# Router logits as a fifth role of the scaled attention, and the newest slot's statistics first on VectorE

## The chip, the cores and the metric

The kernel runs on one core of a Trainium2 chip. The time is that of one execution on the device, in microseconds (us). A core has TensorE (PE in the profile, with its weight loads as PEld), VectorE (DVE), ScalarE (ACT), GpSimd (POOL) and SyncE (SP), each with a queue of its own that runs in order, and DMA queues.

## What is computed

A two-layer transformer on 2048 tokens (16 blocks of 128) of width 256, all in fp32. Layer 0: causal attention, a mixture of experts weighted by inputs, then a layer with scaled attention, a gate and a top-2 router. Layer 1: rotary attention, cross attention, and a second mixture. The change touches the third part of layer 0:

```python
q, k, v = (src @ w for w in (q_w, k_w, v_w))            # 16 heads of 16
scores = einsum(q, k) / 4 * (sigmoid(einsum(q, scale_w)) * 2)[..., None]
out = softmax(scores) @ v
attn = out * sigmoid(out @ gate_w + gate_b) @ out_w
x = _ln(src + attn, n1_g, n1_b)                          # rows "xr"
logits = xr @ moe_gate_w + moe_gate_b                    # 8 experts
top_v, top_i = top_k(logits, 2)
wts = softmax(top_v); chosen = max(top_i)
hh = gelu(_ln(xr @ W1 + B1, G, Bt))
sel = ((hh @ W2 + B2) * rsc + xr)[chosen]
y = _ln(x + sel * sum(wts), n2_g, n2_b)
```

and a layer norm of the residual sum follows.

## The kernel before

The program is a row of blocks with a barrier of all engines between them; within a block each engine has its own instruction list, and semaphores (`wait_ge`, `then_inc`) tie them. The order on every engine is written out by hand.

**Scaled attention.** `attention([SCALED], ...)` walks over the 16 token blocks in a software pipeline of four roles. In step i, role `p` (projection to q, k, v) works on block i, `a` (scores and exponentials) on i-1, `c` (transposes of the probabilities and the weighted sums) on i-2, and `l` (gate, output product, residual, layer norm) on i-3; 19 steps in all. `attention_pe`, `attention_act`, `attention_dve` and `attention_pool` say what each engine does in a step. Names that matter later: `att` (normalised output of the heads, DVE L700), the gate product (`gatew`, PE L514), `gz` and `gth` (gate before and after tanh; DVE L630, ACT L582), `gated` (DVE L636), the query and key product (PE L482, read by DVE L650), `oT` (ACT L602), and `xo`, the normalised rows of a block (POOL L765). SyncE stores `xo` to `xr_dram` (L384). PSUM bank 1 is `VB`: half of it takes the value product, and all of it the transposes of `qhigh`.

**Routing.** `routing` first loads all rows back from `xr_dram` into `rows` (SyncE, L1081, four DMAs). For each of four groups of blocks PE transposes them (L1161), ScalarE copies them out of PSUM (L1150), PE multiplies by `wlog` (L1070), and VectorE adds the bias into `lg` (L1087). Meanwhile GpSimd copies `x2` (tile `kept`) into the other half of `rows` (L1172). VectorE then goes through a chain of small instructions (top 2, ranks, positions), and GpSimd scatters the rows to DRAM by expert with 16 indirect DMAs (L1180).

**Slots.** `slots` handles 23 tiles of 128 rows, each of one expert, again with four roles: `x` (transposes of the rows), `a` (first product, then its statistics on VectorE, `rs1` on GpSimd, `shift1` on VectorE, `hn` on ScalarE), `c` (gelu, second product, `res` and its statistics, `rs2`) and `d` (`ng`, `w3`, its statistics, `rs3`, `z`, and an indirect DMA to the rows' places). GpSimd also prepares `w1`, `xw` and `xpb` for `c`. Five turns of a hardware loop hold four slots each, with three steps before and three behind. The order before on VectorE was `d` up to its statistics, `a`'s statistics, then `z`, `shift1`, `res`; on GpSimd `w1`, `xw`, `xpb`, `rs3`, `rs1`, the DMA, `rs2`.

Of the kernel before, what the change touches and what calls it, by code (L numbers as in the profile page):

```python
# [25 lines left out]
F32 = mybir.dt.float32  # L26
# [4 lines left out]
ALU = mybir.AluOpType  # L31
# [46 lines left out]
def attention_steps(stages, step):  # L78

    for i in range(NB * len(stages) + 3):  # L80
        step(*(at(stages, i - back) for back in range(4)))


def program(nc, t, out):
    ctx = ExitStack()
    with ctx:
# [134 lines left out]
        r_step = sem("r_step")  # L221
        r_exp = sem("r_exp")
# [103 lines left out]
        def attention(stages, kept, prefetch):  # L326
# [9 lines left out]
            xT = sb("xT", [P, KT + 1, P])  # L336

# [86 lines left out]
            def attention_pe(pe):  # L424
# [5 lines left out]
                def step(p, a, c, l):  # L430
                    if a:
# [7 lines left out]
                        pe.wait_ge(high_kept, 2 * a.n + 2)  # L439
                        transposes(VB, heads(qhigh), NG, qkT_made)  # L440
# [49 lines left out]
                    if a:  # L490
                        scores(a, 2)
                    if p:
# [56 lines left out]
            def attention_act(act):  # L549
# [7 lines left out]
                def step(p, a, c, l):  # L557
# [16 lines left out]
                    if p:  # L574
# [3 lines left out]
                        act.copy(xT[:, 0:n, :], VB[:, 0:n * P]).then_inc(xT_kept, 1)  # L578
                    if l and l.stage == SCALED:
# [33 lines left out]
            def attention_dve(dve):  # L613
                def step(p, a, c, l):
# [130 lines left out]
            def attention_pool(pool):  # L745
                def step(p, a, c, l):
# [13 lines left out]
                    if l and l.stage == SCALED:  # L760
# [3 lines left out]
                        wait(pool, x_stored[l.p], stored(l))  # L764
                        pool.tensor_tensor(xo[l.p][:], tmpb[:, D:2 * D], n1b[:], ALU.add).then_inc(ln_done, 1)  # L765

                for i in range(NB * len(stages) + 3):
                    step(*(at(stages, i - back) for back in range(4)))
# [274 lines left out]
        def routing(posu, meta, se, x2):  # L1043
# [6 lines left out]
            xinT = [sb(f"r_xinT_{i}", [P, KT, GB * P]) for i in range(2)]  # L1050
            lg = sb("lg", [P, NB, E])
# [13 lines left out]
            def logits(pe, g):  # L1065
                pe.wait_ge(r_xT_kept, (g + 1) * KT)
                wait(pe, r_logit_kept, g - 1)
                for b in range(GB):
                    for k in range(KT):
                        ins = pe.matmul(bank[4 + g % 2][:, b * E:(b + 1) * E], xinT[g % 2][:, k, b * P:(b + 1) * P], wlog[:, k, :],  # L1070
                                        start=k == 0, stop=k == KT - 1)
                ins.then_inc(r_logit_made, 1)

            down = descend[:].unsqueeze(1).broadcast_to([P, NB, E])

            with nc.Block() as block:
# [7 lines left out]
                def _(dve):  # L1084
                    for g in range(NGR):
                        dve.wait_ge(r_logit_made, g + 1)
                        dve.tensor_tensor(lg[:, g * GB:(g + 1) * GB, :], bank[4 + g % 2][:, 0:GB * E].rearrange("p (b e) -> p b e", b=GB),  # L1087
                                          blog[:].unsqueeze(1).broadcast_to([P, GB, E]), ALU.add).then_inc(r_logit_kept, 1)
                    dve.wait_ge(r_logit_kept, NGR)
# [8 lines left out]
                    link(dve.tensor_reduce(v1[:], lg[:], AX.X, ALU.max))  # L1098
                    link(dve.tensor_tensor(eq[:], lg[:], over(v1), ALU.is_equal))
# [3 lines left out]
                    link(dve.scalar_tensor_tensor(flat(lg2), flat(hit), -BIG, flat(lg), ALU.mult, ALU.add))  # L1103
# [41 lines left out]
                def _(act):  # L1145
                    for g in range(NGR):
# [648 lines left out]
```

## Time and profile before

| what | us |
|---|---|
| median of 3 runs | 1676.02 |
| lowest, highest | 1672.72, 1676.49 |
| the profiled execution | 1680.01 |
| its span | 1678.2 |
| PE, DVE busy in it | 1488.6, 1198.6 |
| ACT, POOL busy in it | 789.1, 423.7 |

The scaled attention ends at about 833 us of the span, routing at about 893, and the slots at about 1059. A row of the timeline gives start, duration, engine, line, operation, the tiles written and read, and in brackets how long the engine had been idle and who ended that. The idle time of an engine off the chain costs nothing.

### The profile page before, as it was taken

The page shows a single profiled execution, that of the slowest core. Times are in us where ns is not written, and L with a number is a line of the kernel's source. Part 1 is how long each engine was busy: PE and PEld are TensorE (multiplying, and loading weights), DVE is VectorE, ACT ScalarE, POOL GpSimd, SP SyncE. Part 2 cuts the span into 40 slices and gives each one's busy share as a digit, 9 for nine tenths or more (in the row PEclk, how much of TensorE's full clock was granted, in tenths as well). Part 3 has the DMA queues.
Part 4 walks back from the last instruction along what each step waited for, and adds up shares of the span by engine and source line. Part 5 has one row for each costly group of instructions (what it writes and reads, how often), then busy time and mean ns, then how long its engine had stood idle before and what let it go on. Part 6 is the DMA issues. An engine that isn't in the chain of part 4 may idle for free. (4 is left out here: it accounts for less than half of the span.)

```text
span 1678.2 us, 29974 instructions
## 1 busy us (share of the span) xinstructions
PE 1488.6 (89%) x9738; PEld 1121.7 (67%) x9761; DVE 1198.6 (71%) x2550; ACT 789.1 (47%) x2075; POOL 423.7 (25%) x523
## 2 busy tenths in 40 slices
PE   6999989999999969999545888599999999769997
PEld 4666679988998946666443544366667777558886
DVE  4888864555455668888423777599999999677777
ACT  4677731222112147777312343476677777423332
POOL 2222131112020022222324777121222222340000
PEclk9999989999999989999757999799999999879999
DMA  5330010000000040000112211200001000000000
GB/s 174 125 115 15 1 52 26 25 12 25 12 25 13 0 201 11 11 11 11 50 71 84 62 59 42 110 20 20 20 30 30 21 20 11 1 1 1 13 14 26
DMA packets 37252, 65.81 MB, mean 39 GB/s; under 512 B 8068, under 2 KB 26501, under 8 KB 36364
## 3 DMA queue, kind: packets, MB, share of 16 engines
q1 hardware_dynamic: 33164, 51.82, 9.4%
q0 software_dynamic: 3968, 12.48, 2.0%
q8 instruction: 64, 1.05, 0.3%
q14 instruction: 56, 0.46, 0.1%
HBM read 45.54 MB, written 19.66 MB: 39 GB/s over the span
## 5 line engine op out<-in xcount | busy, mean ns | idle before, releaser
L554 ACT ACTIVATE probs<-bank,negmax 128x128 f32<-128x128 f32 x1024 | 289.1, 386 | 75.6 <-DVE negmax L712 75.6
L754 POOL TENSOR_TENSOR qlow<-qk,qhigh 128x512 fp32r<-128x512 f32 x64 | 82.2, 1284 | 539.9 <-ACT qhigh L598 539.9
L944 ACT ACTIVATE hid_high<-bank 128x512 fp32r<-128x512 f32 x128 | 76.7, 599 | 273.7 <-PE bank L899 273.7
L974 DVE SCALAR_TENSOR_TENSOR hid_low<-bank,hid_high 128x512 fp32r<-128x512 f32 x128 | 87.6, 689 | 140.1 <-ACT hid_high L944 137.6
L712 DVE TENSOR_REDUCE negmax<-bank 128x4 f32<-128x512 f32 x256 | 171.0, 683 | 12.7 <-PE bank L528 12.6
L708 DVE COPY probsT<-bank 128x512 f32<-128x512 f32 x256 | 169.6, 684 | 14.0 <-PE bank L427 12.2
L427 PE MATMUL bank<-ident,probs 128*128 128x128 f32 x1024 | 150.3, 280 | 0.0
L913 PE MATMUL bank<-wb_high,hid_high 128*128 128x256 f32 x512 | 144.3, 282 | 0.0
L915 PE MATMUL bank<-wb_high,hid_low 128*128 128x256 f32 x512 | 144.2, 282 | 0.0
L914 PE MATMUL bank<-wb_low,hid_high 128*128 128x256 f32 x512 | 144.1, 281 | 0.0
L527 PE MATMUL bank<-kdiag,qhT 128*128 128x512 f32 x256 | 129.7, 507 | 1.5 <-ACT probs L554 1.2
L427 PEld LDWEIGHTS bank<-ident,probs 128*128 128x128 f32 x1024 | 111.5, 141 | 25.4 <-issue 23.8
L543 PEld LDWEIGHTS bank<-probsT,v 128*32 128x32 f32 x2048 | 43.1, 108 | 89.6 <-issue 57.4
L543 PE MATMUL bank<-probsT,v 128*32 128x128 f32 x2048 | 99.1, 283 | 2.8 <-DVE probsT L708 0.8
L897 PE MATMUL bank<-xT_high,wa_high 128*128 128x512 f32 x256 | 101.2, 395 | 0.0
L528 PE MATMUL bank<-kdiag,qlT 128*128 128x512 f32 x256 | 101.0, 395 | 0.0
L898 PE MATMUL bank<-xT_low,wa_high 128*128 128x512 f32 x256 | 101.0, 395 | 0.0
L899 PE MATMUL bank<-xT_high,wa_low 128*128 128x512 f32 x256 | 101.0, 394 | 0.0
L482 PE MATMUL bank<-wqkv,xT 128*128 128x512 f32 x192 | 95.8, 623 | 4.3 <-ACT xT L578 4.3
L914 PEld LDWEIGHTS bank<-wb_low,hid_high 128*128 128x128 f32 x512 | 96.5, 188 | 1.3
L913 PEld LDWEIGHTS bank<-wb_high,hid_high 128*128 128x128 f32 x512 | 96.4, 188 | 1.3
L915 PEld LDWEIGHTS bank<-wb_high,hid_low 128*128 128x128 f32 x512 | 96.4, 188 | 0.0
(272 smaller groups left out, 3452.7 us busy)
## 6 DMA issues: line engine op xcount, KB each, us to landing
routed_dram<-fill POOLq DMA_DIRECT2D x1, 5934.0 KB, 21.0
t_row<-routed_dram SPq DMA_DIRECT2D x23, 258.0 KB
w_raw<-in_wa SPq DMA_DIRECT2D x8, 512.0 KB, 3.2
w_raw<-in_wb SPq DMA_DIRECT2D x8, 512.0 KB, 3.2
wa<-in_wa SPq DMA_DIRECT2D x1, 4096.0 KB, 12.1
wb<-in_wb SPq DMA_DIRECT2D x1, 4096.0 KB, 22.2
x<-x_dram SPq DMA_DIRECT2D x32, 128.0 KB, 2.1
wqkv<-in_wqkv SPq DMA_DIRECT2D x1, 2304.0 KB, 8.4
```

The costliest lines, as they stand in the source:

```text
L427: ins = pe.transpose(dst[:, k * P:(k + 1) * P], src_of(k), ident[:])
L527: pe.matmul(s[:], qhT[:, g, :], kdiag[:, g], start=a.stage != CAUSAL, stop=False)
L528: pe.matmul(s[:], qlT[:, g, :], kdiag[:, g], start=False, stop=True).then_inc(s_made, 1)
L543: ins = pe.matmul(OTB[HP * r:HP * (r + 1), g * P:(g + 1) * P], v[c.p][:, HG * g + r, :], probsT[g % 2][:, r, :], start=True, stop=True, sk ...
L554: ins = act.activation(probs[g][:, r, :], SB[g % 2][:, r * P:(r + 1) * P], ACT.Exp, bias=negmax[:, g, r:r + 1])
L708: dve.tensor_copy(probsT[g % 2][:].rearrange("p r q -> p (r q)"), PTB[g % 2][:]).then_inc(probsT_kept, 1)
L712: dve.tensor_reduce(negmax[:, g, :], SB[g % 2][:].rearrange("p (r k) -> p r k", r=HG), AX.X, ALU.max, negate=True).then_inc(max_kept, 1)
L897: pe.matmul(z[:], wah[u][:, k, w], xTh[:, k, cols(g)], start=k == 0, stop=False)
L898: pe.matmul(z[:], wah[u][:, k, w], xTl[:, k, cols(g)], start=False, stop=False)
L913: pe.matmul(o, hidh[i % 2][:, c, w], wbh[u][:, c, :], start=c == 0, stop=False)
L914: pe.matmul(o, hidh[i % 2][:, c, w], wbl[u][:, c, :], start=False, stop=False)
L915: ins = pe.matmul(o, hidl[i % 2][:, c, w], wbh[u][:, c, :], start=False, stop=c == HC - 1)
```

## The change

Three things move. The scaled attention gets a fifth role `d`, on block i-4, and so a 20th step: PE transposes `xo` of that block straight from SBUF into the free half of `VB`, ScalarE copies it to `xrT`, PE multiplies it by `wlog`, and ScalarE copies the 8 columns into `lg`. Routing keeps only one VectorE addition of the bias for all 16 blocks (`lgb`); the rows are still loaded for the scatter, and GpSimd now waits for them. In the slot loop `a` comes first on VectorE and on GpSimd.

```diff
@@ attention_pe
+                        if a.stage == SCALED:
+                            wait(pe, r_logit_kept, a.b - 3)
                         transposes(VB, heads(qhigh), NG, qkT_made)
...
                         product(l, gatew, gate_made)
+                    if d and d.stage == SCALED:
+                        pe.wait_ge(ln_done, d.n + 1)
+                        pe.wait_ge(qT_kept, 2 * min(d.n + 4, NB * SCALED + NB) - 1)
+                        wait(pe, r_logit_kept, d.b)
+                        transposes(VB[:, D:2 * D], lambda k: xo[d.p][:, k * P:(k + 1) * P], KT, r_xT_made)
...
                         scores(a, 2)
+                    if d and d.stage == SCALED:
+                        pe.wait_ge(r_xT_kept, d.b + 1)
+                        for k in range(KT):
+                            ins = pe.matmul(VB[:, D:D + E], xrT[:, k, :], wlog[:, k, :], start=k == 0, stop=k == KT - 1)
+                        ins.then_inc(r_logit_made, 1)
@@ attention_act
                         act.copy(xT[:, 0:n, :], VB[:, 0:n * P]).then_inc(xT_kept, 1)
+                    if d and d.stage == SCALED:
+                        act.wait_ge(r_xT_made, d.b + 1)
+                        act.copy(xrT[:].rearrange("p k n -> p (k n)"), VB[:, D:2 * D]).then_inc(r_xT_kept, 1)
...
                         act.copy(oT[:], OTB[:]).then_inc(oT_kept, 1)
+                    if d and d.stage == SCALED:
+                        act.wait_ge(r_logit_made, d.b + 1)
+                        if p:
+                            act.wait_ge(qkv_made, 2 * p.n + 2)
+                        act.copy(lg[:, d.b, :], VB[:, D:D + E]).then_inc(r_logit_kept, 1)
@@ attention_pool
+                        wait(pool, r_xT_made, l.b - 1)
                         pool.tensor_tensor(xo[l.p][:], tmpb[:, D:2 * D], n1b[:], ALU.add).then_inc(ln_done, 1)
@@ routing, vector
-                    for g in range(NGR):
-                        dve.wait_ge(r_logit_made, g + 1)
-                        dve.tensor_tensor(lg[:, g * GB:(g + 1) * GB, :], bank[4 + g % 2][:, 0:GB * E].rearrange("p (b e) -> p b e", b=GB),
-                                          blog[:].unsqueeze(1).broadcast_to([P, GB, E]), ALU.add).then_inc(r_logit_kept, 1)
-                    dve.wait_ge(r_logit_kept, NGR)
+                    dve.tensor_tensor(lgb[:], lg[:], blog[:].unsqueeze(1).broadcast_to([P, NB, E]), ALU.add).then_inc(r_biased, 1)
+                    dve.wait_ge(r_biased, 1)
@@ routing, scalar and tensor: transposes, copies and logits() removed
@@ routing, gpsimd
                     pool.wait_ge(x2_copied, 1)
+                    for g in range(NGR):
+                        pool.wait_ge(r_loaded[g], 16)
                     pool.wait_ge(row_meta, 1)
```

In the attention, PE's rows of one full step around the gate product, in the program before (`kept` is the input of `p`):

```order
L427 MATMUL bank7<-ident,probs_1_1 128x128 x4
L514 MATMUL bank3<-gatew,attT_1 128x256 x2
L427 MATMUL bank1<-ident,kept 128x128 x2
L527 MATMUL bank4<-kdiag_1,qhT_1 128x512
L528 MATMUL bank4<-kdiag_1,qlT_1 128x512
```

and in the changed one, the same place:

```order
L430 MATMUL bank7<-ident,probs_1_1 128x128 x4
L529 MATMUL bank3<-gatew,attT_1 128x256 x2
L430 MATMUL bank1<-ident,xo_1_1 128x128 x2
L430 MATMUL bank1<-ident,kept 128x128 x2
L542 MATMUL bank4<-kdiag_1,qhT_1 128x512
```

Two transposes of `xo` stand between the gate product and those of `kept`. The logit matmuls stand further down, between the third group of scores and the value product.

In the slot loop, GpSimd's rows of one slot before:

```order
L1249 TENSOR_SCALAR t_w1<-t_row_1 128x1
L1252 TENSOR_SCALAR t_xw<-t_row_1,t_w1 128x256
L1254 TENSOR_TENSOR t_xpb<-t_row_1,n2b 128x256
L1259 TENSOR_TENSOR t_rs_2<-t_var_2,minus_half 128x1
L1264 TENSOR_TENSOR t_rs_0<-t_var_0,minus_half 128x1
L1270 DMA x3_dram<-t_z_0,t_token_0 2048x256
L1276 TENSOR_TENSOR t_rs_1<-t_var_1,minus_half 128x1
```

and after (`t_rs_0` is `rs1`, `t_rs_1` is `rs2`, `t_rs_2` is `rs3`):

```order
L1245 TENSOR_TENSOR t_rs_0<-t_var_0,minus_half 128x1
L1252 TENSOR_SCALAR t_w1<-t_row_1 128x1
L1255 TENSOR_SCALAR t_xw<-t_row_1,t_w1 128x256
L1257 TENSOR_TENSOR t_xpb<-t_row_1,n2b 128x256
L1262 TENSOR_TENSOR t_rs_2<-t_var_2,minus_half 128x1
L1268 DMA x3_dram<-t_z_0,t_token_0 2048x256
L1274 TENSOR_TENSOR t_rs_1<-t_var_1,minus_half 128x1
```

`rs1` went from behind `rs3` to ahead of `w1`. VectorE's rows of one slot before:

```order
L1369 SCALAR_TENSOR_TENSOR t_ng<-t_res,t_mv_1,n2g 128x256
L1371 SCALAR_TENSOR_TENSOR t_w3<-t_ng,t_rs_1,t_xpb 128x256
L1372 BN_STATS t_st_2<-t_w3 128x6
L1361 BN_AGGR t_mv_2<-t_st_2 128x2
L1374 TENSOR_SCALAR t_var_2<-t_mv_2 128x1
L1379 BN_STATS t_st_0<-bank0 128x6
L1361 BN_AGGR t_mv_0<-t_st_0 128x2
L1381 TENSOR_SCALAR t_var_0<-t_mv_0 128x1
L1391 TENSOR_SCALAR t_z_0<-t_w3,t_mv_2,t_rs_2 128x256
L1396 SCALAR_TENSOR_TENSOR t_shift1<-t_mv_0,t_rs_0 128x1
L1402 SCALAR_TENSOR_TENSOR t_res<-bank5,t_rw,t_xw 128x256
```

and after:

```order
L1367 BN_STATS t_st_0<-bank0 128x6
L1359 BN_AGGR t_mv_0<-t_st_0 128x2
L1369 TENSOR_SCALAR t_var_0<-t_mv_0 128x1
L1374 SCALAR_TENSOR_TENSOR t_ng<-t_res,t_mv_1,n2g 128x256
L1376 SCALAR_TENSOR_TENSOR t_w3<-t_ng,t_rs_1,t_xpb 128x256
L1381 SCALAR_TENSOR_TENSOR t_shift1<-t_mv_0,t_rs_0 128x1
L1384 BN_STATS t_st_2<-t_w3 128x6
L1359 BN_AGGR t_mv_2<-t_st_2 128x2
L1386 TENSOR_SCALAR t_var_2<-t_mv_2 128x1
L1396 TENSOR_SCALAR t_z_0<-t_w3,t_mv_2,t_rs_2 128x256
L1402 SCALAR_TENSOR_TENSOR t_res<-bank5,t_rw,t_xw 128x256
```

The three instructions of `a` went ahead of `ng`, and `shift1` ahead of the statistics of `w3`; the order of the rest is the same.

## Rows read from the trace of the kernel before

**Rows 1.** Windows: stretch, length, busy us (count) of PE, PEld, DVE, ACT, POOL; PEclk, DMA, GB/s.

```profile
643.00:802.00 159.00, 150.82 (x1134) 106.70 (x1133) 140.86 (x301) 116.78 (x350) 48.24 (x61) 1.00 0.03 11
...
833.00:869.00 36.00, 21.55 (x100) 21.16 (x100) 9.64 (x38) 4.90 (x9) 4.21 (x4) 0.50 0.18 59
```

**Rows 2.** Waits, 640 to 800 us: total us, times, longest.

```profile
DVE tmpa L650 <- PE bank L482: 13.5, 12, 1.1
...
PEld bank L427 <- DVE att L700: 10.5, 12, 0.9
```

**Rows 3.** Timeline of one attention step: start, us, engine, line, operation, idle before.

```profile
722.19 0.73 POOL L765 TENSOR_TENSOR xo<-tmpb,n1b 128x256 f32<-128x256 f32 x1
...
723.27 0.36 PEld L427 LDWEIGHTS bank<-ident,kept 128*128 128x128 f32 x2
...
724.44 0.42 ACT L582 ACTIVATE gth<-gz 128x256 f32<-128x256 f32 x1 [0.16 <-DVE gz L630]
...
731.45 0.59 ACT L602 COPY oT<-bank 128x512 f32<-128x512 f32 x1 [0.98 <-PE bank L543]
...
732.09 0.66 PE L427 MATMUL bank<-ident,oT 128*128 128x128 f32 x4
...
733.50 0.25 DVE L695 RECIPROCAL rden<-bank 128x16 f32<-128x16 f32 x1
...
735.42 0.73 POOL L765 TENSOR_TENSOR xo<-tmpb,n1b 128x256 f32<-128x256 f32 x1
```

**Rows 4.** Timeline of routing, from the attention's last rows on.

```profile
829.95 0.72 POOL L765 TENSOR_TENSOR xo<-tmpb,n1b 128x256 f32<-128x256 f32 x1
832.88 3.05 SPq L1081 DMA_DIRECT2D rows<-xr_dram  x4
832.91 3.60 POOL L1172 COPY rows<-kept 128x4096 f32<-128x4096 f32 x1 [2.24 <-POOLq L792]
...
850.86 6.95 PEld L1070 LDWEIGHTS bank<-wlog,r_xinT 128*128 128x128 f32 x32
...
857.94 0.19 DVE L1087 TENSOR_TENSOR lg<-bank,blog 128x32 f32<-128x32 f32 x1 [3.22 <-PE bank L1070]
...
868.54 1.11 POOL L1180 DMA_INDIRECT routed_dram<-rows,posu  x1 [31.71 <-DVE rows L1138]
```

**Rows 5.** Single lines and tile `xr_dram`: duration ns min/median/max; landing of its DMAs.

```profile
L680 DVE TENSOR_TENSOR kparts<-qk,kparts x64: 414/1166/1489, 18.3 to 1431.5; 128x256 fp32r<-128x256 f32 x64
...
L1592 DVE TENSOR_TENSOR f_hid_low<-f_hid,f_hid_high x40: 691/693/12649, 1467.6 to 1666.1; 128x512 fp32r<-128x512 f32 x40
...
L1371 DVE SCALAR_TENSOR_TENSOR t_w<-t_ng,t_rs,t_xpb x23: 483/641/660, 911.1 to 1050.7; 128x256 f32<-128x256 f32 x23
...
DMA to landing us min/median/max: 1.7/1.7/6.6
```

**Rows 6.** Timeline of one slot.

```profile
961.33 0.48 DVE L1369 SCALAR_TENSOR_TENSOR t_ng<-t_res,t_mv,n2g 128x256 f32<-128x256 f32 x1 [0.69 <-POOL t_rs L1276]
...
963.42 0.70 DVE L1379 BATCH_NORM_STATS2 t_st<-bank 128x6 f32<-128x512 f32 x1
...
964.69 0.41 DVE L1391 TENSOR_SCALAR t_z<-t_w,t_mv,t_rs 128x256 f32<-128x256 f32 x1
964.73 0.55 POOL L1264 TENSOR_TENSOR t_rs<-t_var,minus_half 128x1 f32<-128x1 f32 x1 [0.60 <-DVE t_var L1381]
...
965.52 0.48 DVE L1402 SCALAR_TENSOR_TENSOR t_res<-bank,t_rw,t_xw 128x256 f32<-128x256 f32 x1
...
967.64 0.24 POOL L1249 TENSOR_SCALAR t_w<-t_row 128x1 f32<-128x1 f32 x1
967.67 0.48 DVE L1369 SCALAR_TENSOR_TENSOR t_ng<-t_res,t_mv,n2g 128x256 f32<-128x256 f32 x1 [0.69 <-POOL t_rs L1276]
...
969.00 0.72 POOL L1254 TENSOR_TENSOR t_xpb<-t_row,n2b 128x256 f32<-128x256 f32 x1
...
969.90 0.57 POOL L1259 TENSOR_TENSOR t_rs<-t_var,minus_half 128x1 f32<-128x1 f32 x1 [0.18 <-DVE t_var L1374]
```

More of the change, by code:

```diff
@@ L78, in attention_steps @@
 def attention_steps(stages, step):
-    for i in range(NB * len(stages) + 3):
-        step(*(at(stages, i - back) for back in range(4)))
+    for i in range(NB * len(stages) + (4 if SCALED in stages else 3)):
+        step(*(at(stages, i - back) for back in range(5)))
 def program(nc, t, out):
@@ L323, in program, with attention @@
         start.close()
-        def attention(stages, kept, prefetch):
+        def attention(stages, kept, prefetch, lg=None):
             scope = ExitStack()
@@ L336, in attention @@
             xT = sb("xT", [P, KT + 1, P])
+            if stages[0] == SCALED:
+                xrT = sb("xrT", [P, KT, P])
             qk = sb("qk", [P, 2, H, DK])
@@ L764, in step @@
                         wait(pool, x_stored[l.p], stored(l))
+                        wait(pool, r_xT_made, l.b - 1)
                         pool.tensor_tensor(xo[l.p][:], tmpb[:, D:2 * D], n1b[:], ALU.add).then_inc(ln_done, 1)
                 for i in range(NB * len(stages) + 3):
-                    step(*(at(stages, i - back) for back in range(4)))
+                    step(*(at(stages, i - back) for back in range(5)))
                     if stages[0] == CAUSAL and i == 4:
@@ L1049, in routing @@
             rows = sb("rows", [P, NB, ROW])
-            xinT = [sb(f"r_xinT_{i}", [P, KT, GB * P]) for i in range(2)]
-            lg = sb("lg", [P, NB, E])
+            lgb = sb("lgb", [P, NB, E])
             def row(name, shape=(NB, E)):
@@ L1145, in _ @@
                 def _(act):
-                    for g in range(NGR):
-                        for k in range(KT):
-                            act.wait_ge(r_xT_made, g * KT + k + 1)
-                            wait(act, r_logit_made, g - 1)
-                            act.copy(xinT[g % 2][:, k, :], bank[2 * (g % 2) + k][:]).then_inc(r_xT_kept, 1)
                     act.wait_ge(r_step, R_DIFF)
@@ L1155, in _ @@
                 def _(pe):
-                    for g in range(NGR):
-                        pe.wait_ge(r_loaded[g], 16)
-                        wait(pe, r_xT_kept, (g - 1) * KT)
-                        for k in range(KT):
-                            for b in range(GB):
-                                ins = pe.transpose(bank[2 * (g % 2) + k][:, b * P:(b + 1) * P], rows[:, g * GB + b, k * P:(k + 1) * P], ident[:])
-                            ins.then_inc(r_xT_made, 1)
-                        if g:
-                            logits(pe, g - 1)
-                    logits(pe, NGR - 1)
                     pe.wait_ge(r_step, R_ONEHOT)
@@ L1242, in step @@
                     def step(x, a, c, d):
+                        if a:
+                            n, i, turn = a
+                            pool.wait_ge(t_h, n * 3 + 3)
+                            wait(pool, t_hn, n)
+                            pool.tensor_tensor(rs1[:], var1[:], minus_half[:, 0:1], ALU.pow).then_inc(t_rs1, 1)
                         if c:
@@ L1706, in program @@
                 se = scope.enter_context(nc.sbuf_tensor("se", [P, SLOTS], I32))
[L1707 to L1708 removed]
+                lg = scope.enter_context(nc.sbuf_tensor("lg", [P, NB, E], F32))
+                attention([SCALED], kept, [(wa[:], t["wa1"]), (wb[:], t["wb1"])], lg)
+                routing(posu, meta, se, kept, lg)
                 slots(se, wa, wb)
```

58 lines of the change are left out of this document (23 added, 35 removed).

## The prediction

> **What bounds the kernel now.** I read the windows by stage first, to see where the engines that the change touches stand idle, then the waits of the scaled attention, then the timelines of one attention step, of the routing block and of one slot.
>
> The windows [rows 1] show two very different stages. In the scaled attention TensorE is busy 150.8 of 159 us at full clock. In the first part of the routing block, 833 to 869 us, the granted clock is 0.50 (the 1.2 GHz level), TensorE has 21.6 us of work, VectorE 9.6 us, and nothing else runs beside them: this stretch is a chain.
>
> In the attention a step takes 13.2 us (`xo` starts at 722.19 and at 735.42 [rows 3]) and two engines hand it to each other. The waits [rows 2] say that once a step VectorE waits 1.1 us for TensorE's query and key product (L650), and TensorE 0.9 us for VectorE's `att` (L700). These are their only real gaps, so the loop is: `att` done, a stretch of unbroken TensorE work to the end of that product, a stretch of unbroken VectorE work from L650 to the next `att`, together the 13.2 us. Whatever is put on TensorE between its transposes of `att` and the end of the product lengthens the step; what is put elsewhere has slack until it becomes late for one of these two stretches.
>
> In routing [rows 4] the block starts at 832.88; the rows come back from DRAM, PE's last 32 loads for the logits take 6.95 us, the last bias addition starts at 857.94, and the first scatter DMA at 868.54. So 10.6 us lie from the last addition to the scatter, and 25.1 us before it serve the logits.
>
> In the slot loop [rows 6] a slot takes 967.67 - 961.33 = 6.34 us. VectorE is nearly always busy, but `ng` (L1369) waits 0.69 us for GpSimd's `rs2`.
>
> **The routing block.** Its 32 transposes, eight ScalarE copies, 32 logit matmuls and the wait for the rows go. What is late next is not the logits but VectorE's port. The new addition `lgb` has two SBUF inputs (before, one came from PSUM) and now starts with the block, when GpSimd starts its copy of `x2` into `rows`, 3.60 us long [rows 4]. Three rows show what such a meeting costs [rows 5]: L680, two SBUF inputs, takes 1.166 us beside GpSimd's subtraction and 0.414 at best; L1592, also two SBUF inputs, takes 0.69 us and once 12.65, while GpSimd ran weights through without a pause; and L1371 0.641 instead of 0.483. So I let the addition start when the copy ends. If VectorE should be first at the start, the comparison two instructions later is caught instead, which is the same within 0.6 us. The way from block start to first scatter is then 3.6 + 10.6 + 0.1 (128 columns for 32) = 14.3 us, against 868.54 - 832.88 = 35.7 before: **minus 21.3 us**. The rows needed by the scatter were issued in the first 3.1 us of the block [rows 4] and took at most 6.6 us to land [rows 5], so they are there by about 9.7 and the new GpSimd waits for them cost nothing. The bounds: without the collision the way is 10.8 us and the gain 24.9; with it, nothing worse than the copy's 3.6 us can come of it, since GpSimd has no longer work there.
>
> The Trainium skill ("SBUF — State Buffer", Who interferes with whom) says that a VectorE instruction with two SBUF inputs contends with a GpSimd instruction that reads SBUF, and that the second to start is blocked fully. By that rule the sum is the 21.3; by a reading that the two only share bandwidth it would be nearer 24.9.
>
> **The attention.** Per block of tokens TensorE gets two transposes of `xo` and two matmuls on 8 columns, ScalarE a copy of 256 columns and one of 8.
>
> The transposes stand after the gate product, inside TensorE's stretch. Their `ln_done` is early enough: GpSimd's `xo` ends at 722.92 and the load for the next transposes starts at 723.27 [rows 3]. A short load costs 0.11 us at full clock (at half clock 32 take 6.95 us [rows 4], 0.217 each). So the two transposes cost between 0.22 us and the 0.36 us that the two of `kept` show [rows 3]; the logit matmuls, four loads, cost 0.43. They lie in VectorE's stretch. Behind them wait the value product, the last two weighted sums, ScalarE's `oT` copy and the transposes of `oT`, whose end VectorE needs for its reciprocal at 733.50; `oT` is copied from 731.45, 0.59 us, and the four transposes take 0.66 [rows 3], which makes 732.75 and leaves some 0.7 us of slack. 0.43 fits.
>
> On ScalarE the 8-column copy has no row; it lies between nothing and the 0.42 us of `gth`; I take 0.2, since a copy of so few columns is nearer to an instruction's fixed part. Queued behind it are the value copy and the third group of exponentials. ScalarE is then 0.6 us late (0.43 + 0.2), gives back half of it in its idle time before the `attT` copy, and meets the copy of `xrT` (0.4) before `gth`. `gth` (724.44, with 0.16 idle before it) comes about 0.3 late, `gated` and PE's transposes of it with it, just ahead of the query and key product. TensorE's own 0.22 lies under the same 0.3. I take **0.3 us a step**; the lower bound is 0.22, the upper one all added work, 0.36 + 0.43 on TensorE and 0.4 + 0.2 on ScalarE, 1.4. Twelve full steps give 3.6. The three draining steps have the same pattern at less load: 0.9. A 20th step is new: after the last `xo` (829.95 + 0.72) come transposes, copy, four loads, copy, some 0.5 + 0.4 + 0.9 + 0.2 and four handovers, 2.6 us to the end, where the store and the barrier took 2.2: 0.5. Sum **plus 5.1 us** (bounds 3 and 23).
>
> **The slot loop.** Moved, none added. VectorE takes the statistics of the newest slot first, so `rs2` is computed under them and the 0.69 us wait of `ng` goes. But GpSimd takes `rs1` ahead of `w1`, `xw`, `xpb`, and `rs3` stays behind these three. The new chain, from [rows 6]: statistics to `rs1` start 964.73 - 963.42 = 1.31; `rs1` 0.55; `w1` and `xw` to `xpb` 969.00 - 967.64 = 1.36; `xpb` 0.72; `rs3` 0.57 and 0.03 to hand over; `z` 0.41; `res` to the next slot's first instruction 967.67 - 0.69 - 965.52 = 1.46. That is 6.41 us, against 6.34: VectorE waits for `rs3` at `z`, about 0.9 us, in place of `rs2` at `ng`. The indirect DMA moves later with `z`; `rs2` behind it is still done about when `ng` comes up. SyncE's loads wait for `w3`, which comes earlier in the new order.
>
> Added to it: `ng` and `w3`, both with two SBUF inputs, now run just when GpSimd wants to start `rs1` and `w1`. L1371 shows 0.16 us of such a meeting; in the new order `ng` (0.48 us) follows the statistics directly and starts about 0.14 us ahead of `rs1` (an estimate from the gaps of [rows 6]), so it could hold `rs1` for 0.34. I take 0.2: 6.61 us, 20 x 0.27 = 5.4, and 0.6 for the longer drain. **Plus 6.0 us**, bounds plus 1.4 (no meeting) and plus 18.4 (second rival). PE's clock does not change this: its stretches have slack there.
>
> **Sum.** -21.3 + 5.1 + 6.0 = -10.2 us. The profiled execution took 1680.0 us (span 1678.2) and would go to 1669.8; the median of the three runs is 1676.0, 4.0 lower, so I predict **1665.8**.
>
> **The rivals.** First, *the wait really goes*: if `rs3` is early enough (the three GpSimd steps shorter, or overlapped), a slot takes 6.34 - 0.69 = 5.65 us, -13.8, and the kernel 1646. For it speaks that the 0.69 is VectorE's longest wait in a slot; against it that GpSimd's in-order queue puts 1.36 + 0.72 us between `rs1` and `rs3`, `rs3` another 0.57, and no row is shorter.
>
> Second, *the port drags in every slot*: `ng` holds `rs1` its full 0.34, `w3` then comes behind `rs1` and holds `w1` for 0.48, and all of it is on the new chain: 6.41 + 0.34 + 0.48 = 7.23 us, 17.8 and 0.6 for the drain, total +2.2, 1678. For it: [rows 5]. Against: the `rs` and `w1` tiles are 128x1 and may be read in a moment, and L1371 lost only 0.16 us beside an `xw` of 256 columns. The rule of full blocking on the page of the Trainium skill named above, taken literally, gives this result.
>
> Third, *routing is not held*: 24.9, total -13.8, 1662. L1592's 12.65 us speaks against it.
>
> Fourth, on the other side, *the attention pays all*: the copies on ScalarE push `gth` and the gated transposes, and each waits for the next, so that TensorE's 0.65 and ScalarE's 0.6 all land on the step: 16 x 1.25 + 0.5 = 20.5, total +5.2, 1681. It makes the kernel slower as soon as a step grows by more than (21.3 - 6.0 - 0.5) / 16 = 0.93 us. For it: TensorE's stretch has no gap. Against: [rows 2] show one real gap a step on each side, and the four pieces fall on different sides of it.
>
> **How the numbers follow.** Forecast 0.58, wait goes 0.09, routing not held 0.10, port drags 0.14, attention pays all 0.06, other losses 0.03. About 0.3%, 5 us, is what can be told from no change. Faster by more holds in the first three: 0.76, a little off for the forecast's upper tail. Within 0.3%: the drag and that tail, 0.16. Slower: 0.08. The range reaches to the drag above, 1678, and to light attention (3), no meeting in the slots (1.4) and unheld routing below: 1676.0 - 20.5, 1655; the first rival and the slower cases, 0.18, stay out.
>
> **What would show it.** In the changed profile: VectorE's first addition in routing 3 us longer than 0.3, or a gap of GpSimd's copy; the first scatter some 14.3 us after the block's first DMA; the attention step 13.5 us long, with `gth` later; the slot step near 6.6, with the wait in front of `z` (for `rs3`) and none in front of `ng`; `rs1` longer than 0.55. The prediction is wrong if a slot is under 6.2 or over 6.9 us, if an attention step grows by more than 0.6, or if the scatter starts before 12 us.

## The result, and the profile after

| | before | after |
|---|---|---|
| median of the runs, us | 1676.18 (4 runs) | 1665.61 (4 runs) |
| lowest, highest | 1672.72, 1676.49 | 1664.64, 1668.18 |
| profiled execution, its span | 1680.01, 1678.2 | 1664.84, 1663.0 |

The ratio is 0.9944, 95% interval 0.9926 to 0.9962: the change makes the kernel about 10 us faster (6 to 12). The two profiled executions differ by 15.2 us, more than the medians. The stages tell where:

| stage | how read | before | after | difference | predicted |
|---|---|---|---|---|---|
| up to the first `xo` | start of `xo` | | | -2.0 | 0 |
| attention, first to last `xo` | starts of `xo` | 187.07 | 190.00 | +2.9 | +4.6 |
| last `xo` ended to routing's first DMA | | 2.21 | 2.71 | +0.5 | +0.5 |
| routing's first DMA to first scatter | | 35.66 | 14.20 | -21.5 | -21.3 |
| scatter to the first slot's statistics | | 33.09 | 33.02 | -0.1 | 0 |
| statistics to the next stage's first DMA | | 157.56 | 164.46 | +6.9 | +6.0 |
| behind the slots | rest of the span | | | -2.0 | 0 |

The terms of the change sum to -11.3 us, and the 4.0 us in stages that it doesn't touch are the difference of two single executions.

**The attention step.** Timeline of the changed kernel, one step (start, us, engine, line, operation, idle before). It answers to [rows 3].

```profile
706.38 0.42 DVE L723 TENSOR_TENSOR att<-bank,rden 128x256 f32<-128x256 f32 x1
...
708.02 0.74 POOL L789 TENSOR_TENSOR xo<-tmpb,n1b 128x256 f32<-128x256 f32 x1
...
709.10 0.36 PEld L430 LDWEIGHTS bank<-ident,xo 128*128 128x128 f32 x2
...
709.43 0.25 PEld L430 LDWEIGHTS bank<-ident,kept 128*128 128x128 f32 x2
709.64 0.19 PEld L542 LDWEIGHTS bank<-kdiag,qhT 128*128 128x128 f32 x1
...
710.49 0.43 ACT L600 ACTIVATE gth<-gz 128x256 f32<-128x256 f32 x1
...
715.61 0.64 PEld L505 LDWEIGHTS bank<-wlog,xrT 128*128 128x128 f32 x4
...
718.43 0.17 ACT L625 COPY lg<-bank 128x8 f32<-128x8 f32 x1
...
719.82 0.42 DVE L723 TENSOR_TENSOR att<-bank,rden 128x256 f32<-128x256 f32 x1
...
721.46 0.73 POOL L789 TENSOR_TENSOR xo<-tmpb,n1b 128x256 f32<-128x256 f32 x1
```

A step takes 13.43 us (mean of twelve; one is 708.02 to 721.46) where it took 13.22 [rows 3]. These are two more rows of the same step in the kernel before:

```profile
720.56 0.42 DVE L700 TENSOR_TENSOR att<-bank,rden 128x256 f32<-128x256 f32 x1
...
723.60 0.19 PEld L527 LDWEIGHTS bank<-kdiag,qhT 128*128 128x128 f32 x1
```

They show where the step grew. From `att` to the load behind the gate product it is 2.71 us before (720.56 to 723.27, `kept`) and 2.72 in the changed kernel (706.38 to 709.10, `xo`). From `att` to the load behind the transposes of `kept` it is 3.04 before (to 723.60) and 3.26 in the changed kernel (to 709.64). The 0.22 us come in at the two new transposes. `gth` has no idle time ahead of it any more, and starts 4.11 us behind `att` (710.49) for 3.88 (724.44), later by the same 0.2. The logit matmuls stand behind the query and key product. The waits of 643 to 802 us answer to [rows 2] (total us, times, longest):

```profile
DVE tmpa L673 <- PE bank L492: 13.6, 12, 1.1
...
PEld bank L430 <- DVE att L723: 5.0, 12, 0.4
```

VectorE still waits 1.1 us a step for TensorE's product; TensorE's wait for `att` has shrunk from 0.9 to 0.4.

**Routing.** The same view answers to [rows 4]:

```profile
834.30 2.03 SPq L1095 DMA_DIRECT2D rows<-xr_dram  x4
834.33 3.60 POOL L1168 COPY rows<-kept 128x4096 f32<-128x4096 f32 x1 [2.73 <-POOLq L816]
834.34 3.73 DVE L1099 TENSOR_TENSOR lgb<-lg,blog 128x128 f32<-128x128 f32 x1 [4.34 <-PEq L816]
...
848.50 1.11 POOL L1178 DMA_INDIRECT routed_dram<-rows,posu  x1 [10.26 <-DVE rows L1149]
```

The addition starts 0.01 us after GpSimd's copy, and ends 0.14 us after it: 3.73 us for 128 columns. The scatter starts 14.20 us after the block's first DMA. The four loads of the rows are issued in 2.03 us, and each landed within 7.3 us of its issue.

**The slots.** One slot of the changed kernel, answering to [rows 6]:

```profile
952.14 0.48 DVE L1374 SCALAR_TENSOR_TENSOR t_ng<-t_res,t_mv,n2g 128x256 f32<-128x256 f32 x1
952.19 0.84 POOL L1245 TENSOR_TENSOR t_rs<-t_var,minus_half 128x1 f32<-128x1 f32 x1
...
953.02 0.24 POOL L1252 TENSOR_SCALAR t_w<-t_row 128x1 f32<-128x1 f32 x1
...
953.47 0.94 POOL L1255 TENSOR_SCALAR t_xw<-t_row,t_w 128x256 f32<-128x256 f32 x1 [0.20 <-POOL t_w L1252]
...
954.38 0.72 POOL L1257 TENSOR_TENSOR t_xpb<-t_row,n2b 128x256 f32<-128x256 f32 x1
955.06 0.56 POOL L1262 TENSOR_TENSOR t_rs<-t_var,minus_half 128x1 f32<-128x1 f32 x1
955.66 0.41 DVE L1396 TENSOR_SCALAR t_z<-t_w,t_mv,t_rs 128x256 f32<-128x256 f32 x1 [1.41 <-POOL t_rs L1262]
...
958.65 0.48 DVE L1374 SCALAR_TENSOR_TENSOR t_ng<-t_res,t_mv,n2g 128x256 f32<-128x256 f32 x1
```

From `ng` to `ng` it is 6.51 us here; over 20 slots, by the starts of the newest slot's statistics (892.09 to 1023.29), 6.56, where it was 6.34 [rows 6]. GpSimd works from `rs1` to `rs3` with no gap but the 0.20 us that `xw` waits for GpSimd's own `w1`, and VectorE waits for `rs3` in front of `z`. Nothing waits in front of `ng`. The single lines of the changed kernel (duration ns min/median/max) answer to [rows 5]:

```profile
L1245 POOL TENSOR_TENSOR t_rs<-t_var,minus_half x23: 543/751/839, 882.8 to 1024.6; 128x1 f32<-128x1 f32 x23
...
L1376 DVE SCALAR_TENSOR_TENSOR t_w<-t_ng,t_rs,t_xpb x23: 483/485/572, 893.8 to 1037.4; 128x256 f32<-128x256 f32 x23
```

`rs1` took 0.55 us [rows 6]; beside `ng` it takes 0.54, 0.75 or 0.84. `w3`, which took 0.64 beside `xw` [rows 5], is back at 0.48. The waits of the slots (881 to 1046 us) say the same in one line:

```profile
DVE t_z L1396 <- POOL t_rs L1262: 28.2, 23, 1.5
```

The slots of the changed kernel are not all alike, and the single ones tell more than the mean:

```profile
925.93 0.50 DVE L1374 SCALAR_TENSOR_TENSOR t_ng<-t_res,t_mv,n2g 128x256 f32<-128x256 f32 x1
925.97 0.54 POOL L1245 TENSOR_TENSOR t_rs<-t_var,minus_half 128x1 f32<-128x1 f32 x1
...
944.36 0.70 DVE L1367 BATCH_NORM_STATS2 t_st<-bank 128x6 f32<-128x512 f32 x1 [0.32 <-issue]
```

`rs1` takes only its 0.54 in four of the slots with an `ng`, and three of these slots are 6.17 to 6.20 us long (here from `ng` at 925.93 to the next at 932.13); where it takes 0.84, a slot is 6.5 to 6.6 (952.14 to 958.65 is 6.51). So what `ng` adds to `rs1` is added to the slot. And in every fourth slot, once per turn of the hardware loop, VectorE stands 0.3 us ahead of the newest slot's statistics with no wait that the profile shows; that slot takes up to 6.86 us (937.50 to 944.36). In the kernel before, single slots differ by no more than 0.04 us from 6.34 in the same stretch.

### The profile page after: what moved, and what is told of

It is laid out like the page before. It is cut to its first block and busy times, and to the rows that moved or that the text cites. A ratio compares the mean times of both kernels' runs of the same rounds, so it can differ in the third digit from the quotient of the medians.

```text
span 1663.0 us, 30019 instructions
## 1 busy us (share of the span) xinstructions
PE 1481.4 (89%) x9760; PEld 1116.2 (67%) x9761; DVE 1197.3 (72%) x2547; ACT 788.9 (47%) x2099; POOL 427.1 (26%) x523
```

## The experiments

Ten kernels ran, in three groups, each beside runs of the kernel before on its chip (1678.38, 1675.19 and 1677.66 us median). The ratios are to those.

| label | us median | ratio to before, 95% interval | slot us |
|---|---|---|---|
| the change | 1665.61 | 0.9944 (0.9926 to 0.9962) | 6.56 |
| e1_attention_only | 1659.92 | 0.9882 (0.9846 to 0.9918) | 6.38 |
| e2_slots_only | 1681.43 | 1.0026 (1.0011 to 1.0041) | 6.59 |
| e3_x2_on_scalar | 1660.22 | 0.9896 (0.9867 to 0.9924) | 6.54 |
| e4_rs3_before_xpb | 1657.83 | 0.9871 (0.9837 to 0.9905) | 6.24 |
| e5_warm_tensor | 1663.47 | 0.9928 (0.9905 to 0.9951) | 6.57 |
| e6_xo_late | 1668.60 | 0.9961 (0.9945 to 0.9977) | 6.59 |
| e7_shift_first | 1665.73 | one run | 6.6 |
| e8_xw_on_scalar | 1651.31 | 0.9856 (0.9826 to 0.9886) | 5.79 |
| e9_old_order_xw_on_scalar | 1657.82 | 0.9879 (0.9851 to 0.9906) | 6.20 |
| e10_xw_x2_warm | 1646.11 | 0.9818 (0.9797 to 0.9838) | 5.79 |

**e1: the attention and routing alone.** The slot loop is that of the kernel before. Against the changed kernel:

```diff
 def step(x, a, c, d):                 # VectorE
-    if a: (statistics of the newest slot)
     if d: ng, w3
-    if a: shift1
     if d: statistics of w3
+    if a: (statistics of the newest slot)
     ...
     if d: z
+    if a: shift1
```

> The logits in the attention and the shorter routing block, with the slot loop of before. Theory (three separate terms: routing -21.5, attention +3.4, slots +6.9 us by the two profiles): the kernel is faster than the changed one by the slots' 6.9 us, near 1659, ratio to before about 0.989, and a slot takes 6.34 us again. Rival (the slot loop's loss comes from the shifted start, the clock or the code before it, not from its order): it stays near 1665 and a slot takes 6.5 to 6.6 us.

Measured: 0.9882, on 1678 us a gain of 20 us (14 to 26); the prediction's two terms for these parts, -21.3 and +5.1, make -16.2. The attention step is 13.43 us and the addition `lgb` 3.73, as in the changed kernel; a slot takes 6.38 us.

**e2: the slot order alone**, in the kernel before (the same pieces the other way round, attention and routing untouched).

> The kernel of before with the slot loop's new order alone. Theory: slower than before by about 7 us (near 1683, ratio 1.004), a slot at 6.6 us, VectorE waiting 1.2 to 1.5 us for rs3 ahead of z. Rival (the order is neutral or a gain by itself, and only loses together with the rest): within 1 us of before or up to 14 us faster.

Measured: 1.0026 (1.0011 to 1.0041), 4 us slower (2 to 7), a slot 6.59 us (908.26 to 1040.12, 20 slots). So the second half of the change costs time by itself, and the whole gain is the routing's. The ratios of e1 and e2 multiply to 0.9908, against 0.9944 for both; the interval of e1 alone is wide enough for that.

**e3: the copy of `x2` on ScalarE.**

```diff
 @block.scalar
+    act.copy(rows[:, :, D:2 * D], x2[:]).then_inc(x2_copied, 1)
     act.wait_ge(r_step, R_DIFF)
 @block.gpsimd
-    pool.tensor_copy(rows[:, :, D:2 * D], x2[:]).then_inc(x2_copied, 1)
```

> The changed kernel with the copy of x2 into rows made by ScalarE (idle there) instead of GpSimd. Theory (the bias addition is held by GpSimd's copy for the copy's whole length): the addition takes 0.3 us instead of 3.73, the first scatter starts 10.8 us after the block's first DMA instead of 14.2, the kernel is 3.4 us faster than the changed one. Rival (the addition waits for something else at the start of the block, as the barrier or its own first fetch): it stays at 3.7 us and the time doesn't move.

Timeline of routing in e3:

```profile
835.76 3.60 ACT L1157 COPY rows<-kept 128x4096 f32<-128x4096 f32 x1 [0.28 <-PEq L816]
835.78 0.29 DVE L1099 TENSOR_TENSOR lgb<-lg,blog 128x128 f32<-128x128 f32 x1 [4.34 <-PEq L816]
...
846.52 1.11 POOL L1178 DMA_INDIRECT routed_dram<-rows,posu  x1 [10.38 <-DVE rows L1149]
```

The same copy takes the same 3.60 us, but the addition beside it 0.29 instead of 3.73, and the scatter starts 10.8 us after the block's first DMA (835.74), 3.4 us earlier than in the changed kernel. The addition and nothing else had been held, by GpSimd's copy. The time, 0.9896, is 5 us better than these 3.4 would make it; the runs of the kernel before on that chip lie between 1672.97 and 1682.27, so the reading rests on the trace. That the second to start of such a pair is blocked fully is also the rule of the Trainium skill ("SBUF — State Buffer", Who interferes with whom); by that rule the addition would take the rest of the copy and its own work, 3.59 + 0.29 = 3.88 us, and the trace agrees within 0.15 with 3.73.

**e4: `rs3` ahead of `xpb` on GpSimd.**

```diff
-    xpb = x2 + n2b
     if d: rs3 = var3 ** -0.5
+    if c: xpb = x2 + n2b
```

> The changed kernel with GpSimd's rs3 taken ahead of xpb in each slot. Theory (a slot is as long as the chain rs1, w1, xw, xpb, rs3, z, res, statistics): xpb's 0.7 us leave the chain, a slot takes 5.95 us instead of 6.6, the loop is 13 us shorter, the kernel near 1653. Rival (VectorE, TensorE or the loads of the rows bind just below 6.6 us, the wait for rs3 being only slack): a slot stays above 6.4 us and the gain is under 4 us.

Measured: a slot takes 6.24 us (895.08 to 1019.81, 20 slots), 0.32 less than in the changed kernel; that GpSimd's queue ahead of `rs3` is the chain is supported, but `xpb`'s 0.72 us brought less than half of itself. The timeline of e4 tells where the rest went:

```profile
960.86 0.56 POOL L1260 TENSOR_TENSOR t_rs<-t_var,minus_half 128x1 f32<-128x1 f32 x1
961.39 0.72 POOL L1264 TENSOR_TENSOR t_xpb<-t_row,n2b 128x256 f32<-128x256 f32 x1
961.55 0.71 DVE L1398 TENSOR_SCALAR t_z<-t_w,t_mv,t_rs 128x256 f32<-128x256 f32 x1 [0.82 <-POOL t_rs L1260]
```

`xpb` now runs under `z`. `z` reads one tensor of SBUF, and was 0.41 us in both kernels; here it takes 0.71 or 0.80 in 22 of 23 slots, 0.80 in the median. So a new collision gives back 0.3 to 0.4 us. The page of the Trainium skill named at e3 counts VectorE's tensor_scalar among the operations that can take the port shared with GpSimd, although it has one tensor input; the trace agrees. I had taken only operations with two inputs in SBUF for exposed.

**e5: TensorE kept busy.** In the changed profile the first two slots' statistics lie 4.86 us apart, in the one of before 2.86.

```diff
 @block.tensor                          # routing, behind the rank matmuls
+    for k in range(200):
+        pe.transpose(bank[7][:, 0:P], ident[:], ident[:])
 @block.tensor                          # slots, ahead of the first
+    for k in range(14):
+        pe.transpose(bank[7][:, 0:P], ident[:], ident[:])
```

> The changed kernel, with work on TensorE that nothing reads: 200 transposes of the identity into bank 7 behind the rank matmuls of the routing block, and 14 more ahead of the first slot. It tests whether the granted clock is what makes the first slots slower than before. There, the first to the second slot's statistics take 4.86 us (886.38 - 881.52), with the clock at 0.50 until about 885, against 2.86 in the kernel before, whose TensorE had been busy with the logits' transposes in the same routing block. Theory (clock): with the clock at 1.00 when the slots start, first to second goes back to about 2.9, and the way from the first transposes (876.13) to the first statistics (881.52), 5.4 us, goes to about 3. Together some 4 us less, 20 x 0 in the later slots: 1661.6 against 1665.6. Rival: the slow start is the order of the roles or the table load of ScalarE (1.28 us), and first to second stays near 4.9: no change. Second rival: the idle TensorE between the last scatter and the first slot, 3 us and more, lets the clock fall again, and it is 0.50 when the first slot starts, which also gives no change.

The windows at the start of the slots (us, busy and instructions of PE, PEld, DVE, ACT, POOL, granted clock, DMA share, GB/s), first of the changed kernel, then of e5:

```profile
882.00:885.00 3.00, 3.00 (x4) 1.30 (x5) 0.71 (x4) 1.68 (x3) 0.57 (x1) 0.50 0.03 2
885.00:888.00 3.00, 2.89 (x11) 1.57 (x10) 1.03 (x3) 1.68 (x4) 0.32 (x1) 0.73 0.00 0
```

```profile
855.00:865.00 10.00, 10.00 (x94) 10.00 (x93) 0.00 (x0) 0.00 (x0) 7.56 (x9) 1.00 0.55 209
...
873.00:879.00 6.00, 3.10 (x14) 2.85 (x14) 0.00 (x0) 0.00 (x0) 0.00 (x0) 0.50 0.16 45
879.00:882.00 3.00, 1.74 (x6) 0.87 (x6) 0.00 (x0) 0.37 (x1) 0.00 (x0) 0.93 0.43 94
```

In e5 the clock was at the 2.4 GHz level while the unread transposes ran, fell back to 1.2 in the 6.5 us without work behind them, and was up again when the first rows came: first transposes to first statistics 3.33 us (879.93 to 883.26) for 5.39, and first to second statistics 2.74 for 4.86. So the second difference is the clock's, and not the order's or the table load's. But is it the change's? e6, e7, e8 and e9 have the same instructions there as the changed kernel, and no added work; their first to second took 2.74, 2.83, 2.95 and 2.88, with the clock up by about 885 (e6: 0.95 in 885 to 888), while e1, e3 and e4 took 4.86. It differs between executions, and I can't put it down to the missing logit work. Nor is that work ruled out: e1, e3 and e4 ran on one chip, where e2, with the logits still in routing, took 2.96, and e6 to e9 ran on two others. Whether the chip, the moment or the missing work decides it stays open. To the third statistics the slow start costs 1.2 us (10.57 against e2's 9.36, e5's 9.29), since the next slot is shorter after it. The first difference, 2 us, no kernel without the unread work has. Of the time, e5's ratio 0.9928 and the change's 0.9944 have intervals that overlap: a gain of 3 us, not resolved.

**e6: the transposes of `xo` later.**

```diff
 transposes(gated); product of query and key
+if d: transposes(VB[:, D:2 * D], xo, KT)       # was ahead of the transposes of kept
 if c: weighted_values(c, 1)
```

> The changed kernel, with TensorE's two transposes of xo moved from ahead of the query and key product to behind it, and ScalarE's copy of them with them. In the changed kernel an attention step takes 13.43 us against 13.22 before; TensorE's part ahead of the query and key product grew by the two transposes, about 0.21 to 0.25 us by their load and pass. Theory (only what stands between att and the end of that product lengthens a step): the step goes back to about 13.22, 12 steps and the drain give 2.5 to 3 us, 1663. Rival (TensorE is the bound as a whole: it is busy about 95% of the stage, and its total work counts wherever it stands): the step stays at 13.43 and the time at 1665.6. Second rival: the later copy makes the logits, and the value product behind them, late by 0.3 us or more, and the step grows to 13.6 or more.

Measured: none of the three. A step takes 13.50 us, 0.07 more than in the changed kernel; the second rival named what happened, a later ScalarE, and put it at more. The time is no better (1668.60). The timeline of e6 ahead of the product:

```profile
699.05 0.19 PEld L542 LDWEIGHTS bank<-kdiag,qhT 128*128 128x128 f32 x1 [0.45 <-ACT probs L569]
...
702.50 0.38 PE L430 MATMUL bank<-ident,xo 128*128 128x128 f32 x2
702.70 0.42 DVE L673 TENSOR_TENSOR tmpa<-bank,scalew 128x256 f32<-128x256 f32 x1 [1.25 <-PE bank L487]
...
708.75 0.42 DVE L723 TENSOR_TENSOR att<-bank,rden 128x256 f32<-128x256 f32 x1
708.91 1.17 ACT L421 CAST kdiag<-bank 32x512 fp32r<-32x512 f32 x2
```

Where the transposes were, TensorE now waits 0.45 us for ScalarE's exponentials (in 11 of 12 steps). From L673 to `att` all three kernels take 6.05 to 6.06 us; from `att` to L673 it was 7.16 before (720.56 to 727.72), and is 7.39 in the changed kernel and 7.45 in e6 (695.25 to 702.70, with the step). So the growth lies wholly in the stretch between `att` and the product, as predicted. In the changed kernel it is TensorE's two transposes, as the rows above show; in e6 they are gone from there, and the wait for ScalarE has come in their place. How late ScalarE is, its casts beside `att` tell: they start 0.56 us ahead of `att` in the kernel before, 0.06 ahead of it in the changed one (719.76), and 0.16 behind it in e6. Here are the rows of the kernel before:

```profile
733.22 1.18 ACT L418 CAST kdiag<-bank 32x512 fp32r<-32x512 f32 x2
...
733.78 0.42 DVE L700 TENSOR_TENSOR att<-bank,rden 128x256 f32<-128x256 f32 x1
```

The lateness begins at `oT`, which ScalarE copies behind the logit matmuls: 2.33 us ahead of `att` in the kernel before (731.45 [rows 3]), 1.87 in the changed one (717.95), 1.65 in e6 (707.10). In the changed kernel this lateness cost nothing that the rows show: TensorE has no wait of this kind there, and the 0.22 is all accounted for. e6's transposes, now behind the product, make ScalarE another 0.22 late, and there it holds the step. So e6 shows that the slack behind the product is used up, and not what the changed kernel's own lateness would cost without its transposes; that stays open.

**e7: `shift1` ahead of `ng` and `w3`.**

```diff
+    if a: shift1
     if d: ng, w3
-    if a: shift1
     if d: statistics of w3
```

> The changed kernel, with VectorE's shift1 taken ahead of ng and w3, so that VectorE has nothing with two SBUF inputs under way while GpSimd computes rs1. It measures how long ng holds rs1. In the changed kernel rs1 takes 0.54, 0.75 or 0.84 us by turns, 0.55 in the kernel before. Theory: rs1 takes 0.55 in every slot; VectorE waits about 0.6 us for it, but its wait for rs3 in front of z shrinks by no more than that, since w1 and xw follow rs1 sooner; a slot goes from 6.56 to between 6.35 and 6.5 if the hold of rs1 was all on the chain, and w1 or xw now meet ng and w3 instead. Rival: the length of rs1 follows from the statistics that it meets, not from ng, and stays 0.75 and 0.84; then the slot grows by VectorE's wait, to 6.7 or more.

```profile
954.39 0.54 POOL L1245 TENSOR_TENSOR t_rs<-t_var,minus_half 128x1 f32<-128x1 f32 x1
...
954.97 0.16 DVE L1374 SCALAR_TENSOR_TENSOR t_shift<-t_mv,t_rs 128x1 f32<-128x1 f32 x1 [0.66 <-POOL t_rs L1245]
...
955.56 0.58 DVE L1381 SCALAR_TENSOR_TENSOR t_w<-t_ng,t_rs,t_xpb 128x256 f32<-128x256 f32 x1
...
957.21 0.56 POOL L1262 TENSOR_TENSOR t_rs<-t_var,minus_half 128x1 f32<-128x1 f32 x1 [0.18 <-DVE t_var L1386]
957.81 0.41 DVE L1396 TENSOR_SCALAR t_z<-t_w,t_mv,t_rs 128x256 f32<-128x256 f32 x1 [0.55 <-POOL t_rs L1262]
```

`rs1` is back at 0.54 to 0.57 us in all slots, so `ng` is what held it. But a slot takes 6.58, 6.83, 6.58 or 6.46 us by turns, no less than in the changed kernel. (One, in which the granted clock fell to 0.50, took 8.12.) The wait for `rs3` shrank from 1.41 to 0.55, and VectorE waits 0.66 for `rs1` instead; `rs3` now waits 0.18 for VectorE's `var3`. GpSimd's queue and VectorE's way over `w3` to `rs3` are thus nearly as long as each other, and the order of these two instructions only moves the wait.

**e8: `xw` on ScalarE.**

```diff
 @block.gpsimd
-    xw = x1 * w1
 @block.scalar                           # behind the copy of the rows' transposes
+    act.activation(xw[:], rowt[i][:, 0:D], ACT.Identity, scale=w1[:]).then_inc(t_xw, 1)
```

> The changed kernel, with xw (256 columns scaled by w1, 0.94 us on GpSimd) computed by ScalarE instead, after its copy of the rows' transposes. GpSimd then has rs1, w1, xpb, rs3 in a row. Theory (GpSimd's queue from rs1 to rs3 is the chain of a slot): the chain loses 0.94 us, 6.56 to 5.6, which is less than TensorE's own 5.64 us a slot (98.9 us busy in the 115 us of 905 to 1020, times 6.56); with VectorE's 0.69 less than the slot of before, 5.65, as the other floor, a slot takes 5.7 to 6.0: minus 11 to 17 us, 1649 to 1655. Rival 1 (the loads: TensorE already waits 0.6 us a slot for the DMA of par ahead of the rows' transposes): a slot stops at 6.2 or above. Rival 2 (the queue is not the chain, VectorE and the handovers are): no change, 6.5.

```profile
954.32 0.51 ACT L1338 ACTIVATE t_xw<-t_row,t_w 128x256 f32<-128x256 f32 x1 [0.29 <-POOL t_w L1254]
...
954.51 0.72 POOL L1256 TENSOR_TENSOR t_xpb<-t_row,n2b 128x256 f32<-128x256 f32 x1 [0.31 <-DVE t_w L1380]
...
955.50 0.57 POOL L1261 TENSOR_TENSOR t_rs<-t_var,minus_half 128x1 f32<-128x1 f32 x1 [0.26 <-DVE t_var L1390]
...
956.20 0.41 DVE L1400 TENSOR_SCALAR t_z<-t_w,t_mv,t_rs 128x256 f32<-128x256 f32 x1 [0.66 <-POOL t_rs L1261]
```

A slot takes 5.79 us (894.26 to 1010.01, 20 slots) for 6.56, the kernel 0.9856: GpSimd's queue was the chain. Now it has gaps (it waits 0.31 for `w3` and 0.26 for `var3`), VectorE waits only 0.66 in front of `z`, and TensorE is busy 93.7 of 100 us in the slots (905 to 1005), which is 5.4 of the 5.79 us: there is room for no more than a few tenths.

**e9: the same with the old order.** `xw` on ScalarE as in e8, in e1's kernel.

> The changed attention and routing with the slot loop in the order of the kernel before, and xw on ScalarE as in e8. It tells whether the new order in the slots is worth anything once GpSimd's queue is shorter. With xw on GpSimd a slot took 6.34 us in the old order (6.38 in e1) and 6.56 in the new one; with xw on ScalarE the new order took 5.80. Theory (the new order hides rs2 and pays in GpSimd's queue; the old one doesn't hide it): in the old order rs2 follows the residual's statistics and ng waits its 0.69 us whatever else GpSimd does, so a slot takes 6.3, as before or nearly, and the kernel about 1660. Rival (in both orders GpSimd's queue is the chain): the slot falls to about 5.8 here too, and the kernel to 1651.

```profile
953.83 0.48 DVE L1371 SCALAR_TENSOR_TENSOR t_ng<-t_res,t_mv,n2g 128x256 f32<-128x256 f32 x1 [0.73 <-POOL t_rs L1273]
```

A slot takes 6.20 us, 0.1 less than the theory's 6.3: `w3` takes 0.48 us (954.35) with no `xw` beside it on GpSimd, where the kernel before has 0.64 [rows 5]. No wait stands in front of `z` (957.02), and `ng` waits its 0.73 us for `rs2`, as in [rows 6]. So the wait that the change set out to hide is real, and worth 0.4 us a slot (6.20 to 5.79) once `rs3` isn't late; with `xw` on GpSimd the same order loses 0.2 (6.34 to 6.56). These are slots of single profiled executions; the ratios of e8 and e9, 0.9856 and 0.9879, have intervals that overlap.

**e10: three edits together**, those of e3, e5 and e8, in the changed kernel.

> The changed kernel with three edits that each did something alone: xw on ScalarE (e8, slot 5.80 us for 6.56), the copy of x2 on ScalarE (e3, the first scatter 3.4 us earlier) and the unread work on TensorE (e5, the first slot's way from transposes to statistics 3.33 us for 5.39). Theory (they are in different stretches and add up): e8's 0.9856 of the kernel before, less 3.4 and 2.1 us of 1675, 0.32%: 0.982 to 0.983, with a slot of 5.80, the scatter 10.8 us after the block's first DMA, and 3.3 us from the first transposes. Rival: the copy on ScalarE and the scatter's loads, or the unread transposes, lengthen the vector chain of routing, and the gain stays at e8's 0.9856 or is less.

They add up: the addition takes 0.29 us again (at 834.73), and the kernel 0.9818 (0.9797 to 0.9838), 1646.11 us, with a slot of 5.79 (885.70 to 1001.54, 20 slots), the scatter (845.48) at 10.8 us and 3.3 us from the first transposes to the first statistics. It is the fastest of the kernels here, 31 us below the one before.

## Why the prediction came out where it did

1665.8 was forecast and 1665.61 measured. That closeness is partly luck: the profiled executions differ by 4 us in stages that nothing touched, and three of the terms below were off by 1 to 2 us with opposite signs.

**Routing, -21.3.** Right in size and mechanism: -21.5, the addition held until GpSimd's copy ended (3.73 us), then 10.5 us to the scatter, the loads landed in time (by 2.0 + 7.3 = 9.3 us at the latest, for the 9.7 of the sum). e3 shows that the hold is the copy's. The third rival, that routing is not held, falls with it. One caution on the term: what was removed is not a constant. In e2, with the routing of before, that stretch took 32.66 us (833.00 to 865.66), since the granted clock rose for a while under its transposes and logit matmuls (0.84 in 841 to 846 us, where the kernel before shows 0.50); in such an execution the term is -18.5.

**Attention, +5.1.** Right in sign and place, 1.7 too large. The step grew by 0.21 us and not 0.3, twelve times; the drain by 0.4 and not 0.9; the 20th step cost its 0.5. The step that failed is the sizing of ScalarE's lateness: I let it come through `gth` as 0.3, over TensorE's 0.22. Measured from `att`, `gth` comes 0.23 us later and not more, and the load that follows the transposes 0.22: the step pays the transposes, and ScalarE's lateness (0.5 us at its casts) is hidden. e6 shows how little was missing: 0.22 more, and ScalarE holds the step. The fourth rival (the attention pays all) falls: 0.21 a step is far from its 1.25.

**Slots, +6.0.** The mechanism was right: the wait moved from `ng` to `z` (28.2 us in 23 slots), for `rs3`, behind GpSimd's three steps; `rs1` is held by `ng` (e7), as estimated, 0.2 to 0.3 us in most slots (the estimate was up to 0.34). A slot grew by 0.22 and not 0.27 us: +4.4 for 5.4. That this is so close is luck too, for the parts of 6.61 = 6.41 + 0.2 are off by more, with opposite signs. Without the hold a slot takes 6.20: the sum counted instructions that follow one another on an engine in full, and in the rows they overlap by some hundredths (`res` starts at 955.99, 0.33 us behind `z`, and not 0.41). The hold costs 0.2 to 0.3 in most slots, where 0.2 was taken, and the 0.3 us once per turn of the loop were in no term. Start and drain cost more than the 0.6 taken for them: in e2, whose clock rose early, they cost 1.3 (157.56 to 163.83 us in all, less 20 times the 0.25 of its own slots). Only their sum can be compared: the new order takes the statistics first in a step, so that first to third statistics is 9.36 us in e2 for 11.00, and the way behind the last 22.61 for 19.74. The step that failed is the sentence that TensorE's clock does not change this: in the changed kernel's profile it rose late and cost 1.2 us more (10.57 for 9.36). In the old order it costs as much: 12.34 us from the first to the third statistics in e1, 11.00 in the kernel before. In both kernels TensorE stands idle for 33 us ahead of the first slot and the slots begin with the clock at 0.50; how soon it rises then differs between executions. The first rival (the wait really goes, 5.65 us a slot) falls for this kernel; e8 shows what it needed, a GpSimd queue shorter by `xw`, and then it all but comes true with 5.79. The second (the port drags, 7.23) falls: `w1` lies behind `w3`'s start and keeps its 0.24 us, `xw` its 0.94, and only `rs1` is stretched.

**Expectations of the runs that missed.** e4's slot, since `z` is exposed to the port too; the theory and the first rival of e6, since ScalarE was left out; e7's shorter slot, since the other chain was as long; e5's first theory by its size, and the idea behind it, that the change had lost the clock, which stays open.

## What to carry to other kernels

Before an instruction is put first on one engine, write down the whole in-order queue of the engine that answers it, up to the next thing the first one needs: the wait that is hidden comes back behind the last entry of that queue, and the entry to move off is the longest one that anyone else can do. Check for every pair that a new order lets run together on VectorE and GpSimd whether they share a port, one-input operations in SBUF included, and give a long copy that has no hurry to ScalarE. Work put in the slack of one engine still counts for the engines that wait behind it: in e6 0.22 us more of it was enough to hold the step.

## What was not expected of the hardware

`z`, an fp32 tensor_scalar of 256 columns from SBUF to SBUF, takes 0.41 us alone and 0.80 (median of 23) beside GpSimd's 256-column addition. GpSimd's own `xw`, a tensor_scalar as well, lasts 0.94 us, and holds `w3` far less than that: in e7 `w3` starts 0.19 us behind it and takes 0.58 for 0.48. And with the same instructions the granted clock rises sooner in one execution than in another: in 885 to 888 us it was 0.95 in e6, whose first slot's transposes start at 880.32, and 0.73 in the changed kernel, where they start at 876.13; the first two slots' statistics lie 2.74 and 4.86 us apart there. What decides it is open. Last, a hundredth of a microsecond can settle who holds whom: `rs1` takes 0.84 us where it starts 0.05 us behind an `ng` of 0.48 (952.14), and 0.54 where it starts 0.04 behind one of 0.50 (925.93), and the slots are 6.51 and 6.20 us long.
